# Quantiser rows in the query's PSUM bank, the bias in PSUM, work exchanged between GpSimd and VectorE, and new orders on all five engines

**Profiler page.** The page is one execution under the profiler, slowest core; times in us unless marked ns, Lnnn a source line. Parts: engine busy times, 40 slices in busy tenths (PEclk is TensorE's granted clock), DMA queues, the critical chain, the costliest instruction groups (busy, mean ns, idle before and its releaser), DMA issues.

```text
span 1104.3 us, 25934 instructions
## 1 busy us (share of the span) xinstructions
PE 1002.8 (91%) x8192; PEld 820.3 (74%) x8192; DVE 770.8 (70%) x1936; ACT 671.5 (61%) x1544; POOL 836.0 (76%) x1036
## 2 busy tenths in 40 slices
PE   0679999999999999999999999999999999999998
PEld 0357777777777877877777777777777777777776
DVE  4467777777777777777777777777777777777653
ACT  2546765665666676576566566656657657656653
POOL 6458777877887887877787788788787787777644
PEclk9889999999999999999999999999999999999999
DMA  5223433433433433343343343343334334334222
GB/s 178 50 57 67 93 67 83 96 72 75 94 73 83 87 80 75 88 92 70 80 96 73 75 94 73 82 87 79 77 87 92 67 83 97 70 75 87 60 57 66
DMA packets 229030, 89.44 MB, mean 81 GB/s; under 512 B 206112, under 2 KB 224032, under 8 KB 228896
## 3 DMA queue, kind: packets, MB, share of 16 engines
q1 hardware_dynamic: 222752, 71.01, 30.6%
q0 software_dynamic: 6144, 16.79, 5.5%
HBM read 20.65 MB, written 16.78 MB: 34 GB/s over the span
## 4 chain that ended last, share of the span: by engine, by line
POOL 52%; issue 39%; PE 5%; DMA 1%; POOLq 1%; DVE 1%; ACT 0%; ACTq 0%; DVEq 0%; SPq 0%
POOL hid_l L419 14%; POOL raw L351 10%; POOL xs L361 5%; POOL q_eps L396 4%; POOL rstd L379 4%; POOL rstd L406 4%; POOL y_hl L412 3%; POOL k_var L383 3%; POOL h L368 2%; POOL var L373 1%; POOL var L400 1%; POOL v_aug L390 1%; DMA raw<-table,idx_now 1%; POOL idx_now L345 1%; PE ps_d L1048 1%
## 5 line engine op out<-in xcount | busy, mean ns | idle before, releaser
L850 DVE SCALAR_TENSOR_TENSOR hid<-ps_u,sg 128x512 f32<-128x512 f32 x192 | 132.0, 687 | 192.9 <-ACT sg L570 186.7
L419 POOL TENSOR_TENSOR hid_l<-hid,hid_h 128x512 f16<-128x512 f32 x192 | 222.1, 1158 | 53.7 <-ACT hid_h L576 51.8
L547 ACT ACTIVATE o_hl<-ps_o 128x512 f16<-128x512 f32 x64 | 38.2, 597 | 305.7 <-DVE ps_o L799 305.7
L1019 PE MATMUL ps_g<-y_t,gate_w 128*128 128x256 f16 x1536 | 199.0, 273 | 2.8 <-ACT sg L570 2.8
L1019 PE MATMUL ps_u<-y_t,up_w 128*128 128x256 f16 x1536 | 199.0, 273 | 0.0
L1048 PE MATMUL ps_d<-down_w,hid_h 128*128 128x256 f16 x768 | 177.8, 272 | 1.3 <-POOL hid_l L419 1.3
L1048 PE MATMUL ps_d<-down_w,hid_l 128*128 128x256 f16 x768 | 177.8, 272 | 0.0
L1019 PEld LDWEIGHTS ps_g<-y_t,gate_w 128*128 128x128 f16 x1536 | 149.9, 98 | 34.4 <-issue 4.4
L1019 PEld LDWEIGHTS ps_u<-y_t,up_w 128*128 128x128 f16 x1536 | 150.1, 98 | 17.9 <-issue 0.5
L351 POOL DMA_INDIRECT raw<-table,idx_now x128 | 135.3, 1057 | 24.2 <-issue 22.9
L977 PE MATMUL ps_k<-v_aug,k_relu 128*128 128x129 f32 x512 | 73.5, 287 | 59.9 <-ACT v_aug L526 59.9
(11 more groups left out here) (91 smaller groups left out, 2336.7 us busy)
## 6 DMA issues: line engine op xcount, KB each, us to landing
out<-result SPq DMA_DIRECT2D x64, 256.0 KB, 2.4
raw<-table,idx_now POOLq DMA_INDIRECT x128, 3.9
x_t<-x_hl SPq DMA_TRANSPOSE x64, 3.1
o_t<-o_hl SPq DMA_TRANSPOSE x64, 3.0
y_t<-y_hl SPq DMA_TRANSPOSE x64, 4.0
wqkv_f<-w_qkv SPq DMA_DIRECT2D x1, 768.0 KB, 7.8
gate_i<-w_gate SPq DMA_DIRECT2D x1, 768.0 KB, 4.4
up_i<-w_up SPq DMA_DIRECT2D x1, 768.0 KB, 6.2
```

Source lines behind the costliest of these rows:

```text
L419: pool.tensor_tensor(hid_l[:, 2 * p:2 * p + 2, :], hid[:, p, :, :], hid_h[:, 2 * p:2 * p + 2, :], ALU.subtract).then_inc(hl_done, 1)
L850: dve.scalar_tensor_tensor(hid[:, p, :, :], ps_u[:, :, :], 0.5 / INT8, sg[:, n % 2, :, :], ALU.mult, ALU.mult).then_inc(hid_done, 1)
L1019: last = pe.matmul(dst[:, j, :], w[:, c, cols], y[:, half, c, :, :].rearrange("p t d -> p (t d)"), start=(half == 0 and j == 0 and c == 0) ...
```

**Old kernel.**

| what | before |
| --- | --- |
| time, median of 3 runs | 1106.05 us (1105.64 to 1108.04) |
| time of the profiled execution | 1106.28 us |
| its span in the profile | 1104.3 us |
| TensorE busy | 1002.8 us (91%) |
| weight loads (PEld) | 820.3 us (74%) |
| VectorE busy | 770.8 us (70%) |
| ScalarE busy | 671.5 us (61%) |
| GpSimd busy | 836.0 us (76%) |
| chain that ended last | POOL 52%, issue 39%, PE 5% |

**Computes.**

```python
def reference(x, L0_tok_weight, L0_attn_W_qkv, L0_attn_qn_w, L0_attn_kn_w, L0_attn_W_out, L0_attn_b_out, L0_ffn_w_gate, L0_ffn_w_up, L0_ffn_w_down):
    ...
    h = _L0_tok_ref(L0_tok_weight, x)
    h = h + _L0_attn_ref(_layernorm(h, axis=-1), L0_attn_W_qkv, L0_attn_qn_w, L0_attn_kn_w, L0_attn_W_out, L0_attn_b_out)
    h = h + _L0_ffn_ref(_layernorm(h, axis=-1), L0_ffn_w_gate, L0_ffn_w_up, L0_ffn_w_down)
    return h

# the token layer: blocks of 32, scale = amax / 448
    e = jnp.clip(jnp.floor(jnp.log2(safe)), MIN_EXP, MAX_EXP)
    step = jnp.exp2(e - MANT_BITS)
    q = jnp.round(x / step) * step
# the attention: 16 heads of 16, over the 128 tokens of one sequence
    q = rmsnorm(q, qn_w)
    k = rmsnorm(k, kn_w)
    q = jax.nn.relu(q).astype(jnp.float32)
    k = jax.nn.relu(k).astype(jnp.float32)
    kv = jnp.einsum('bhnd,bhne->bhde', k, v)
    out = jnp.einsum('bhnd,bhde->bhne', q, kv)
    k_sum = k.sum(axis=2)
    normalizer = jnp.einsum('bhnd,bhd->bhn', q, k_sum) + EPS_DEN
    out = out / normalizer[..., None]
    return out @ W_out + b_out
# the feed-forward layer: 768 hidden units, int8-valued weights times 1/127
    h = jax.nn.silu(gate) * up
    return jnp.einsum('bsh,dh->bsd', h, wd)
```

**Modification.** The scaled rows `xs`, the shifted rows and the grid lie in the bank of `ps_q` and no longer in SBUF; a group's quantiser and an earlier group's query take turns in it. The attention pieces, the projection and the bias share the two banks of `ps_o`. GpSimd gets `block_scale`, both offsets, `x_low` and the sign of the weights; VectorE gets `scale_rows`, `row_values` and the negated means. The gather reads its indices from `idx_all`. The stage orders of all engines are new (TensorE, GpSimd and part of VectorE are shown).

```diff
+PIECE = 188
+PROJ = 256
+BIAS = 768
+AHEAD = 3
...
-        ps_o = ps("ps_o", [P, TILES, 2, D])
+        ps_o = ps("ps_o", [P, TILES * 2 * D])
...
+        pieces = ps_o[:, 0:TILES * C * PIECE].rearrange("p (t c e) -> p t c e", t=TILES, c=C)
+        bias_ps = ps_o[:, BIAS:BIAS + D]
+        xs = ps_q[:, :, :].rearrange("p c k -> p (c k)")
...
-            def stage_indices(g):
...
-            def scale_rows(g):
-                pool.wait_ge(inv_done, g + 1)
...
-            def row_values(g):
-                pool.wait_ge(grid_done, g + 1)
...
+            def block_scale(g):
+                pool.wait_ge(amax_done, g + 1)
...
+            def offset_1(g):
+                pool.wait_ge(mean1_done, g + 1)
+                pool.wait_ge(rstd1_done, g + 1)
...
+                pool.tensor_tensor(shift1[:, :], minus_mean1[:, :], rstd1[:, :], ALU.mult).then_inc(shift1_done, 1)
...
+            def x_low(g):
+                pool.wait_ge(xh_done, g + 1)
...
+                pool.tensor_tensor(x_hl[:, g % 2, 1, :, :, :], by_feature(xn[:, :, :, :]), x_hl[:, g % 2, 0, :, :, :],
+                                   ALU.subtract).then_inc(xl_done, 1)
...
-                act.activation(q_sq[:, :, :], ps_q[:, :, :], ACT.Square).then_inc(qsq_done, 1)
+                act.activation(ps_q[:, 1, :], ps_q[:, 1, :], ACT.Square).then_inc(qsq_done, 1)
+                act.activation(q_sq[:, :], ps_q[:, 0, :], ACT.Square).then_inc(qsq_done, 1)
...
+            def scale_rows(g):
+                dve.wait_ge(inv_done, g + 1)
+                if g >= AHEAD:
+                    dve.wait_ge(qvar_done, g - AHEAD + 1)
+                if g >= 1:
+                    dve.wait_ge(h0_done, g)
+                dve.tensor_tensor(blocks(xs), blocks(raw[:, g % 2, :]), spread(inv_scale[:, :]),
+                                  ALU.mult).then_inc(xs_done, 1)
+
             def shift_rows(g):
                 dve.wait_ge(magic_done, g + 1)
...
+                dve.scalar_tensor_tensor(xs, magic[:, :], MIN_MAGIC, xs, ALU.max, ALU.subtract).then_inc(shifted_done, 1)
...
+                dve.scalar_tensor_tensor(xs, magic[:, :], MIN_MAGIC, xs, ALU.max, ALU.subtract).then_inc(grid_done, 1)
+
+            def row_values(g):
+                dve.wait_ge(grid_done, g + 1)
...
+                dve.tensor_tensor(blocks(h0[:, g % H_SLOTS, :]), blocks(xs), spread(scale[:, g % 2, :]),
+                                  ALU.mult).then_inc(h0_done, 1)
...
+            def minus_mean_1(g):
...
+                dve.tensor_reduce(minus_mean1[:, :], mv1[:, :, 0:1], AX_X, ALU.add,
+                                  negate=True).then_inc(mean1_done, 1)
...
+                if g >= 1:
+                    dve.wait_ge(proj_done, g)
                 rows = h0[:, g % H_SLOTS, :].rearrange("p (t d) -> p t d", t=TILES)
-                dve.tensor_tensor(rows, rows, bias_row[:, :].unsqueeze(1).to_broadcast([P, TILES, D]),
+                dve.tensor_tensor(rows, rows, bias_ps.unsqueeze(1).to_broadcast([P, TILES, D]),
                                   ALU.add).then_inc(bias_done, 1)
...
             def project_q(g):
...
-                if g >= 1:
-                    pe.wait_ge(qr_done, g)
+                pe.wait_ge(h0_done, min(g + AHEAD, NG))
+                if g >= 1:
                     pe.wait_ge(qvar_done, g)
...
                 pe.wait_ge(kv_done, 2 * (g + 1))
                 pe.wait_ge(qr_done, g + 1)
+                pe.wait_ge(bias_done, g + 1)
                 if g >= 1:
                     pe.wait_ge(h1_done, g)
...
```

More of the change, by code:

```diff
@@ L148, in lm_tower @@
         ps_d = ps("ps_d", [P, TILES, D])
-        small_landed = sem("small_landed")
+        norms_landed = sem("norms_landed")
+        bias_landed = sem("bias_landed")
         wqkv_landed = sem("wqkv_landed")
         wout_landed = sem("wout_landed")
-        ffn_landed = sem("ffn_landed")
+        gate_landed = sem("gate_landed")
+        up_landed = sem("up_landed")
+        down_landed = sem("down_landed")
         idx_landed = sem("idx_landed")
@@ L162, in lm_tower @@
         masks_ready = sem("masks_ready")
-        ffn_w_ready = sem("ffn_w_ready")
-        idx_staged = sem("idx_staged")
+        bias_ready = sem("bias_ready")
+        gate_ready = sem("gate_ready")
+        up_ready = sem("up_ready")
+        down_ready = sem("down_ready")
         rows_landed = [sems(f"rows_landed_{t}", 2) for t in range(TILES)]
@@ L306, in step @@
             def step(s):
-                g = s - 7
+                g = s
+                if live(g):
+                    turn_x(g)
+                g = s - 8
                 if live(g):
@@ L315, in step @@
                     turn_y(g)
[L316 to L320, removed]
+            for s in range(NG + 8):
                 step(s)
@@ L339, in _, with sign_weights @@
             pool.wait_ge(idx_landed, 16)
[L341 to L345 removed]
+            def sign_weights():
+                pool.wait_ge(wqkv_landed, 16)
+                pool.wait_ge(set_dve, 2)
+                for c in range(C):
+                    pool.tensor_tensor(wqkv_f[:, c, 0:2 * D], wqkv_f[:, c, 0:2 * D],
+                                       sign_row[:, :, :].rearrange("p a d -> p (a d)"), ALU.mult).then_inc(wqkv_scaled, 1)
             def gather(g, t):
[L348 removed]
                 if g >= 2:
                     pool.wait_ge(xs_done, g - 1)
+                row = TILES * g + t
                 pool.indirect_dma_start(
                     raw[:, g % 2, t * D:(t + 1) * D], None, table,
[L353 removed]
+                    bass.IndirectOffsetOnAxis(ap=idx_all[:, row:row + 1].bitcast(U32), axis=0),
                 ).then_inc(rows_landed[t][g % 2], 16)
[L356 to L369 removed]
+            def block_scale(g):
+                pool.wait_ge(amax_done, g + 1)
+                if g >= 2:
+                    pool.wait_ge(h0_done, g - 1)
+                pool.tensor_scalar(scale[:, g % 2, :], amax[:, :], 1.0 / MAX_VAL, 2.0 ** -126, ALU.mult,
+                                   ALU.max).then_inc(scale_done, 1)
             def variance_1(g):
@@ L424, in step @@
                 if live(g):
-                    rstd_2(g)
-                g = s - 4
+                    y_low(g)
+                g = s - 3
                 if live(g):
@@ L429, in step @@
                     rstd_1(g)
-                g = s - 7
+                    offset_1(g)
+                if s == 1:
+                    sign_weights()
+                g = s - 5
                 if live(g):
-                    y_low(g)
-                g = s - 1
+                    query_eps(g)
+                g = s
                 if live(g):
                     gather(g, 0)
+                g = s - 3
+                if live(g):
+                    x_low(g)
+                g = s - 9
+                if live(g):
+                    hidden_low(g, 1)
+                g = s - 6
+                if live(g):
+                    variance_2(g)
+                g = s - 4
+                if live(g):
+                    key_variance(g)
+                    key_rstd(g)
+                g = s
+                if live(g):
+                    gather(g, 1)
                 g = s - 9
@@ L438, in step @@
                     hidden_low(g, 2)
-                g = s - 5
+                g = s - 1
                 if live(g):
-                    key_variance(g)
-                    key_rstd(g)
+                    block_scale(g)
+                g = s - 6
+                if live(g):
+                    rstd_2(g)
+                    offset_2(g)
                 g = s - 8
@@ L445, in step @@
                     hidden_low(g, 0)
[L446 to L466, removed]
             for s in range(NG + 9):
@@ L473, in high_weights, with bias_to_psum, high_out_weights, gate_weights @@
             def high_weights():
-                for c in range(C):
-                    act.wait_ge(wqkv_scaled, 2 * c + 2)
-                    act.activation(wqkv_h[:, c, :], wqkv_f[:, c, :], ACT.Copy).then_inc(wqkv_high, 1)
+                act.wait_ge(wqkv_landed, 16)
+                act.activation(wqkv_h[:, :, 2 * D:3 * D], wqkv_f[:, :, 2 * D:3 * D], ACT.Copy,
+                               scale=W_SCALE).then_inc(wqkv_high, 1)
+                act.wait_ge(wqkv_scaled, C)
+                act.activation(wqkv_h[:, :, 0:2 * D], wqkv_f[:, :, 0:2 * D], ACT.Copy).then_inc(wqkv_high, 1)
+            def bias_to_psum():
+                act.wait_ge(bias_landed, 16)
+                act.activation(bias_ps, bias_row[:, :], ACT.Copy).then_inc(bias_ready, 1)
+            def high_out_weights():
                 act.wait_ge(wout_landed, 16)
                 act.activation(wout_h[:, :, :], wout_f[:, :, :], ACT.Copy, scale=W_SCALE).then_inc(wout_high, 1)
[L480 to L484, removed]
+            def gate_weights():
+                act.wait_ge(gate_landed, 16)
+                act.activation(gate_w[:, :, :], gate_i[:, :, :], ACT.Copy).then_inc(gate_ready, 1)
+            def up_weights():
```

(202 more changed lines are left out.)

218 lines of the change are left out of this document (61 added, 157 removed).

**Outcome.** New time over old: 0.9399, so faster.

The changed kernel takes 1040.23 us (median of 4 runs, 1038.86 to 1041.6) against 1106.55 us before (1105.64 to 1108.04): a ratio of 0.9399, with a 95% interval of 0.9382 to 0.9417.

The account below looks back on a forecast made before the run. TensorE was taken to bound the kernel: groups of 15.7 us make 1005 us, plus 68 us of fill and drain, giving 1073 us of span and 1075 us of time, between 1042 and 1112.

Parts of the forecast that it names:

- TensorE bounds the kernel: Whole kernel before the change: TensorE is busy 1002.8 of 1104.3 us, one group of two tiles taking 16.32 us.
- its stop, fed by GpSimd's key_rstd through ScalarE: TensorE before the key-value product, waiting for ScalarE's scaled values: 59.9 us over 63 stops, 0.95 us a group.
- the forecast without stops: TensorE's steady group with its stops taken away: 16.32 - 0.95 = 15.4 us.
- GpSimd comes late to the key variance: GpSimd's order: a gather and a hidden_low stand before the key variance, so the chain of waits runs along GpSimd.
- some of the stop would be left, 15.7 us a group: TensorE's steady group after the change: 15.7 us instead of 15.4 us, 1005 us in all.
- The reason given: New order leaves about 4 us of TensorE work between the keys' second projection and the first key-value product.
- fill and drain grow to 68 us: Start and end of the kernel: a deeper skew, two more TensorE steps, adds perhaps 8 us to about 60 us.
- GpSimd's load would stay near 13 us a group: GpSimd's busy time: passes lost and gained leave it near 13 us, so the gain must come from order.
- the ring through the query's PSUM bank: Quantiser and query steps across three engines: 14.6 us plus 2 us waits, group 16.6 us, 1132 us; slower overall 0.25.

**Why the prediction was right in direction and 35 us off in size.**

The main cause of the 66 us is that TensorE no longer stops before the key-value product. That stop was 1.01 us in a group of 16.33 us, and most of it came from GpSimd's key_variance and key_rstd, two operations on two columns, which were held up by VectorE passes with two inputs in SBUF: 0.66 and 1.13 us instead of 0.20 and 0.72. With the bias alone moved to PSUM in the old kernel, they took 0.20 and 0.77 us, the group fell to 15.52 us, and the time from 1106.0 to 1061.3 us. In the changed kernel the same two take 0.20 and 0.72 us and TensorE is busy for 699.1 of 700 us. There it is the new order and division of work that keeps them clear: they stay as short, 0.19 and 0.72 us, with the rows and the bias back in SBUF.

Point by point:

- That TensorE bounds the kernel and that its stop, fed by GpSimd's key_rstd through ScalarE, is what can be won: right. The stop was put at 0.95 us a group and was 1.01 us by the difference of two groups: TensorE's old list takes 16.33 us with its stops and 15.32 us without, in a run with new orders alone on the other engines. Its new list takes 15.25 us; the forecast without stops was 15.4.
- That GpSimd comes late to the key variance because a gather and a hidden_low stand before it: only part of the cause. Nothing was put down for the stretch of the operations themselves. With the gather and hidden_low still ahead of them and only the bias moved, 0.81 of the 1.01 us went.
- That some of the stop would be left, 15.7 us a group: this is the step that failed. None is left: 15.25 us, and 0.45 us over 64 groups are 29 of the 35 us missed. The reason given was that the new order leaves only about 4 us between the keys and the product. It leaves 3.8 us, but the chain through ScalarE and GpSimd takes only 2.5 and ends 1.3 us early. Had the two small operations kept their 0.88 us of stretch, it would still have ended some 0.4 us early, an estimate, so 4 us were no reason for a stop. The stretch could be read beforehand: the same operation on the same shape, the variance, took 197 ns in the same profile, and key_variance 660.
- That fill and drain grow to 68 us: they are 62.2 us, from 59.4. That is the other 6 us.
- That GpSimd's load would stay near 13 us a group, so that the order and not less work had to bring the gain: the size was off, as its steady busy time went from 13.0 to 11.8 us a group (559.1 and 541.7 us of 700, in groups of 16.33 and 15.25 us). That less work was not needed is right. Putting the two quantiser passes elsewhere in GpSimd's list took them out of the stretch that seemed to matter, and the kernel took 1106.4 us. New orders on three engines, with nothing moved between engines or memories, took 1051.4 us, with collisions shifted onto a gather and a hidden_low, and TensorE was busy for 699.3 of 700 us. So orders alone would have done most of it, with all of GpSimd's work still there. In the kernel as changed, though, order is not enough: with the quantiser rows and the bias in SBUF again it took 1095.9 us. Five VectorE passes then read two SBUF tiles, and two of them stretched, grid_rows from 0.67 to 2.38 us and scale_rows from 0.71 to 1.16, and GpSimd's query_eps went from 0.69 to 1.20. With the bias alone in SBUF it took 1039.7 us, so the bias's place does not count while the rows are in PSUM; the rows alone in SBUF were not run.
- That the ring through the query's PSUM bank could set the group: it does not. TensorE waited 4.0 us in the whole run ahead of the query's projection. Taking the bank's waits out of the version with rows and bias in SBUF changed nothing, 1095.9 us again. There a loop of waits through VectorE, with the stretched grid_rows and scale_rows in it, takes 16.27 us and sets the group.

The parts do not add up, 45 us for the bias and 55 us for orders in the old kernel against 66 us for all: each takes away the same stop. Not settled: how much of the orders' 55 us is the freed operations and how much the shorter loops of waits.

The Trainium skill's "GPSIMD Engine Reference", section "1. Specifications", lists GpSimd's SBUF interfaces as shared with VectorE, with contention for VectorE instructions with two SBUF inputs. The runs agree: moving one input of add_bias to PSUM took key_variance from 660 to 202 ns.

**What to carry to other kernels.**

Compare operations of one kind and one shape on one engine, an add with an add (an undisturbed power on two columns took 0.69 us here and an add 0.20): where one takes three times the other, look at what the neighbouring engine ran at that moment before you count the work. Work moved from GpSimd to VectorE was cheap here with its second operand in PSUM; VectorE passes with two inputs in SBUF were cheap where they fell beside GpSimd work that TensorE did not wait for. Placement and order are two ways to the same end. Before a busy engine is blamed for its load, look for an order with the same work in which the bottleneck does not stop: here there was one, with TensorE busy for 699.3 of 700 us.

**What the runs showed of the hardware.**

Either side can lose, and by more than the other's one instruction. With rows and bias in SBUF, VectorE's grid_rows, 0.67 us in the changed kernel, took 2.42 us when two GpSimd passes of 1.17 and 1.16 us followed each other closely. GpSimd's operations on two columns took 0.35 to 0.51 us more in that kernel and in the kernel before, beside VectorE passes with two SBUF inputs.

Whether the two stretch each other went with a small shift of the start. In the kernel before, key_rstd began 0.13 us after x_low and took 1.13 us. With the bias alone in PSUM it began 0.14 us before x_low, overlapped it for 0.58 us, and neither was stretched (0.72 and 0.68 us). That the start alone decides is argued from these two cases and not shown.

GpSimd's issue of a gather stretched as well: with new orders alone, it took 1.54 us beside two VectorE passes with two SBUF inputs, against 1.07 us before.

Busy time hides part of a stop: TensorE showed 664.0 us busy of 700 before, which would be 15.49 us a group, while the same list without stops took 15.32 us.
